# Values by pairs of heads in every step, and diagonals on ScalarE, in a dense attention core

**Trace summary.** One profiled execution on the slowest core, in us unless ns is written; L12 is line 12 of the kernel. 1 busy time (PEld: TensorE's weight loads), 2 busy tenths in 40 slices (PEclk: granted clock), 3 DMA queues, 4 the chain that ended last, 5 costly groups with the idle time before them and its releaser, 6 DMA issues. The chain is left out here.

```text
span 717.9 us, 13405 instructions
## 1 busy us (share of the span) xinstructions
PE 669.9 (93%) x4608; PEld 583.6 (81%) x4608; DVE 373.9 (52%) x882; ACT 278.8 (39%) x571; POOL 209.2 (29%) x212
## 2 busy tenths in 40 slices
PE   4999889999989999899999999999999989899997
PEld 2456869979969999866777889999998687778886
DVE  6765530353464335657887565325345768766011
ACT  4311421451334543453555423353522535454222
POOL 2833000131102443120753017363451036330000
PEclk9999999999999999999999999999999999999999
DMA  3702154190063653258864145887722798620632
GB/s 104 170 8 53 30 143 107 50 212 1 4 183 104 181 146 82 58 117 215 243 187 85 21 129 168 211 186 173 170 28 51 176 229 232 156 56 2 150 110 71
DMA packets 90283, 86.20 MB, mean 120 GB/s; under 512 B 21601, under 2 KB 78132, under 8 KB 90216
## 3 DMA queue, kind: packets, MB, share of 16 engines
q1 hardware_dynamic: 79064, 70.16, 37.2%
q0 software_dynamic: 9872, 14.40, 10.6%
q10 hardware_dynamic: 1296, 0.98, 0.5%
HBM read 61.28 MB, written 24.35 MB: 119 GB/s over the span
## 5 line engine op out<-in xcount | busy, mean ns | idle before, releaser
L2551 POOL DMA_INDIRECT sum_scratch<-area,f_row_index x45 | 70.7, 1572 | 107.8 <-DVE area L2458 86.4
L2198 PE MATMUL psum<-w,area 128*112 128x192 f32 (+1 forms) x576 | 96.4, 326 | 0.0
L2198 PEld LDWEIGHTS psum<-w,area 128*112 128x112 f32 (+1 forms) x576 | 93.5, 184 | 0.0
L300 PE MATMUL psum<-ident 128*128 128x128 f32 x702 | 87.2, 277 | 3.4 <-PEq L1367 1.3
L300 PEld LDWEIGHTS psum<-ident 128*128 128x128 f32 x702 | 82.7, 192 | 7.1 <-issue 5.8
L2326 DVE TENSOR_TENSOR q_parts<-w,q_parts 128x1536 fp32r<-128x1536 f32 x15 | 26.4, 1759 | 78.4 <-ACT q_parts L2254 78.3
L900 DVE TENSOR_REDUCE neg_max<-psum 128x4 f32<-128x1024 f32 x48 | 58.6, 1221 | 15.1 <-PE psum L798 14.3
L948 POOL TENSOR_TENSOR shift<-ident,neg_max 128x256 fp32r<-128x256 f32 x48 | 38.1, 793 | 64.4 <-DVE neg_max L900 54.7
L810 PE MATMUL psum<-q_parts,k_parts 128*128 128x256 f32 x192 | 52.5, 306 | 0.2
L811 PE MATMUL psum<-shift,ones_r 128*128 128x256 f32 x192 | 48.5, 285 | 0.0
L2282 ACT ACTIVATE area<-psum,b 128x384 f32<-128x384 f32 x48 | 27.9, 582 | 49.2 <-PE psum L2182 49.2
(11 more groups left out here) (286 smaller groups left out, 1383.2 us busy)
## 6 DMA issues: line engine op xcount, KB each, us to landing
w<-in_f_w_dram SPq DMA_DIRECT2D x32, 576.0 KB, 4.6
w<-in_f_w_dram SPq DMA_DIRECT2D x16, 384.0 KB, 5.1
w<-in_f_w_dram SPq DMA_DIRECT2D x32, 192.0 KB, 5.7
q_parts<-q_scratch SPq DMA_DIRECT2D x32, 192.0 KB, 3.6
q_scratch<-area SPq DMA_DIRECT2D x18, 192.0 KB, 2.3
q_parts<-q_scratch SPq DMA_DIRECT2D x32, 96.0 KB, 2.9
k_parts<-k_scratch SPq DMA_DIRECT2D x42, 64.0 KB, 3.5
sorted_scratch<-zeros POOLq DMA_DIRECT2D x1, 2412.0 KB, 16.4
```

What stands on the lines that cost most here:

```text
L300: pe.matmul(net.psum[:, bank, 0:P], net.ident[:, :], net.ident[:, :], start=True, stop=True)
L2198: ins = pe.matmul(out, x.hidden[:, fc, R * c:R * (c + 1)], net.w2[:, b, fc, :], start=(fc == 0), stop=(fc == FCH - 1))
L2551: pool.indirect_dma_start(net.sum_dram[:, :], bass.IndirectOffsetOnAxis(ap=row_index[0:size, b, c:c + 1], axis=0), x.y[0:size, b, c, :], N ...
```

**Old kernel.**

| what | before |
|---|---|
| median of 3 runs | 723.55 us (721.57 to 728.97) |
| the profiled execution's own time | 719.72 us |
| its span | 717.9 us |
| TensorE busy in the span | 669.9 us (93%) |
| VectorE busy | 373.9 us (52%) |
| ScalarE busy | 278.8 us (39%) |
| GpSimd busy | 209.2 us (29%) |
| granted TensorE clock | 0.997 |
| row maxima, L900 | 48 of 1221 ns |
| GpSimd's diagonals, L948 | 48 of 793 ns |
| ScalarE's exponentials into one of the buffers, L869 | 64 of 595 ns |

**Computes.**

```python
attn = jnp.einsum('bqc,bkc->bqk', q * SCALE, k)
...
attn = (attn.reshape(-1, H, W, H, W) + rel_h[:, :, :, :, None] + rel_w[:, :, :, None, :]).reshape(-1, N, N)
attn = jax.nn.softmax(attn, axis=-1)
out = jnp.einsum('bqk,bkc->bqc', attn, v)
```

**Modification.** The values of one pair of heads are summed in every step (`mix_pair`), three steps behind the pair's `look`, in place of those of four heads in every even step. The transposes stay in the odd steps. The diagonals of each pair's first head are written by ScalarE, as two activations that scale the identity by the negated maximum of a row, between the exponentials of the two heads of the pair before; VectorE no longer writes any.

```diff
@@ -552,7 +552,7 @@
     v_set = sem(tag + "_v_set")
     looked, scored, mixed_ps, turned = (sem(f"{tag}_{n}") for n in ("looked", "scored", "mixed_psum", "turned"))
     max_ready, shift_ready = sem(tag + "_max_ready"), sem(tag + "_shift_ready")
-    shift_by_vector = sem(tag + "_shift_by_vector")
+    shift_by_scalar = sem(tag + "_shift_by_scalar")
     exp_done, mix_sb = sem(tag + "_exp_done"), sem(tag + "_mix_chan")
     mixed_sb = sem(tag + "_mixed_sbuf")
     own = sem(tag + "_core_chain")
@@ -737,6 +737,10 @@
         g = s // 2 - 2
         return (i, g) if g >= 0 else (i - 1, g + GROUPS)
 
+    def pair_at(i, s):
+
+        return (i, s - 3) if s >= 3 else (i - 1, s - 3 + PAIRS)
+
     net.clear_retired()
     with nc.Block(no_gpsimd_drain=True) as block:
         @block.sync
@@ -802,7 +806,7 @@
             def score(n, s):
                 need(pe, exp_done, 2 * (n - 1))
                 for b in range(2):
-                    pe.wait_ge((shift_by_vector, shift_ready)[b], n + 1)
+                    pe.wait_ge((shift_by_scalar, shift_ready)[b], n + 1)
                     h = 2 * s + b
                     for k in range(2):
                         out = ps[:, 2 + 2 * (s % 2) + b, IMG_TOK * k:IMG_TOK * (k + 1)].rearrange("p (c t) -> p c t", c=2)
@@ -827,47 +831,58 @@
 
                     pe.wait_ge(k_sb, 4)
                     pe.wait_ge(v_sb, 4)
-                if not peeled or s >= 4:
+                if not peeled or s >= 3:
+                    mix_pair(*pair_at(i, s))
+                if s % 2 == 1 and (not peeled or s >= 5):
                     j, g = quad_at(i, s)
-                    if s % 2 == 0:
-                        mix_quad(j, g)
-                    else:
-                        turn(j * GROUPS + g)
+                    turn(j * GROUPS + g)
                 if not peeled or s >= 1:
                     score(i * PAIRS + (s - 1), (s - 1) % PAIRS)
 
-            def mix_quad(j, g):
-                if g < 2:
-                    pe.wait_ge(v_set, 2 * j + (g + 1))
-                need(pe, mix_sb, j * GROUPS + g)
-                for h in range(GH * g, GH * (g + 1)):
+            def mix_pair(j, t):
+                g = t // 2
+                if t % 2 == 0:
+                    if g < 2:
+                        pe.wait_ge(v_set, 2 * j + (g + 1))
+                    need(pe, mix_sb, j * GROUPS + g)
+                for h in range(2 * t, 2 * t + 2):
                     pe.wait_ge(exp_done, j * HEADS + (h + 1))
                     for k in range(2):
                         ins = pe.matmul(ps[32 * (h % 4):32 * (h % 4 + 1), 6, 0:IMG_TOK], net.v_stage[:, k, h, :],
                                         net.probs_t[h // 2 % 3][:, h % 2, k, :], start=(k == 0), stop=(k == 1))
-                ins.then_inc(mixed_ps, 1)
+                if t % 2 == 1:
+                    ins.then_inc(mixed_ps, 1)
 
             project_tensor(pe)
             for _ in all_steps(pe, step):
                 pass
             last = IMGS * PAIRS
-            mix_quad(IMGS - 1, GROUPS - 2)
+            mix_pair(IMGS - 1, PAIRS - 3)
             score(last - 1, PAIRS - 1)
             turn(IMGS * GROUPS - 2)
-            mix_quad(IMGS - 1, GROUPS - 1)
+            mix_pair(IMGS - 1, PAIRS - 2)
+            mix_pair(IMGS - 1, PAIRS - 1)
             keep_busy(net, pe, BEFORE_TURN, bank=0)
             turn(IMGS * GROUPS - 1)
             keep_busy(net, pe, BEHIND_CORE, bank=0)
 
         @block.scalar
         def _(act):
-            def exponential(n, s, free):
-
-                need(act, mixed_ps, free)
-                for b in range(2):
-                    act.wait_ge(scored, 2 * n + (b + 1))
-                    act.activation(net.probs_t[s % 3][:, b, :, :].rearrange("p k t -> p (k t)"),
-                                   ps[:, 2 + 2 * (s % 2) + b, :], ACT.Exp).then_inc(exp_done, 1)
+            def diagonals(n, s):
+                act.wait_ge(max_ready, n + 1)
+                need(act, scored, 2 * (n - 1))
+                for c in range(2):
+                    ins = act.activation(net.shift[:, s % 2, 0, c, :], net.ident[:, :], ACT.Copy,
+                                         scale=net.neg_max[:, 2 * s, c:c + 1])
+                ins.then_inc(shift_by_scalar, 1)
+
+            def exponential(n, s, free, b):
+
+                if b == 0:
+                    need(act, mixed_ps, free)
+                act.wait_ge(scored, 2 * n + (b + 1))
+                act.activation(net.probs_t[s % 3][:, b, :, :].rearrange("p k t -> p (k t)"),
+                               ps[:, 2 + 2 * (s % 2) + b, :], ACT.Exp).then_inc(exp_done, 1)
 
             def take_mix(quad):
                 act.wait_ge(mixed_ps, quad + 1)
@@ -879,14 +894,19 @@
                 if s % 2 == 0 and (not early or s >= 4):
                     j, g = quad_at(i, s)
                     take_mix(j * GROUPS + g)
+                before = i * PAIRS + (s - 1), (s - 1) % PAIRS, i * GROUPS + (s - 2) // 2
                 if not early or s >= 1:
-                    exponential(i * PAIRS + (s - 1), (s - 1) % PAIRS, i * GROUPS + (s - 2) // 2)
+                    exponential(*before, 0)
+                diagonals(i * PAIRS + s, s)
+                if not early or s >= 1:
+                    exponential(*before, 1)
 
             project_scalar(act)
             for _ in all_steps(act, step):
                 pass
             take_mix(IMGS * GROUPS - 2)
-            exponential(IMGS * PAIRS - 1, PAIRS - 1, IMGS * GROUPS - 1)
+            for b in range(2):
+                exponential(IMGS * PAIRS - 1, PAIRS - 1, IMGS * GROUPS - 1, b)
             take_mix(IMGS * GROUPS - 1)
 
         @block.vector
@@ -899,9 +919,6 @@
                 most = net.neg_max[:, 2 * s:2 * s + 2, :]
                 ins = dve.tensor_reduce(most, ps[:, 0:2, :].rearrange("p b (c k) -> p (b c) k", c=2), AX_X, ALU.max, negate=True)
                 ins.then_inc(max_ready, 1)
-                dve.wait_ge(max_ready, n + 1)
-                need(dve, scored, 2 * (n - 1))
-                dve.tensor_tensor(*shift_of(n, s, 0)).then_inc(shift_by_vector, 1)
 
             def finish(i, g):
 
```

**Estimate beforehand.** The prediction took each attention step as bounded by the longer of TensorE's work and the look-to-maximum-to-next-look loop; 22 odd steps x 0.85 = +19 us, less 2 us for waits absorbed, gave 740 us, range 732 to 747.

**Effect.** The kernel now needs 1.4% more time.

The changed kernel takes 732.66 us (median of 4 runs, 732.2 to 733.96) against 722.56 us (4 runs, 720.54 to 728.97) for the kernel before: ratio 1.0141, 95% interval 1.0095 to 1.0188. It is slower by about 10 us (7 to 14 by the interval). The profiled executions took 732.2 and 719.72 us, with spans of 730.4 and 717.9 us.

A forecast was written before the change was run, and what follows sets the result against it.

The forecast's parts named there:

- Half the heads don't cost half the time: TensorE's values in the attention cores: each head runs four records in a row, so a pair costs a quad's 1.02 us.
- The odd step pays about 0.85 us: Odd attention step: gains 1.02 us of values and about 0.2 us for narrow columns, less a 0.35 us wait.
- The even step stays near 2.7 us: Even attention step, limited by TensorE: with a pair costing what a quad did, its length stays near 2.7 us.
- 2 us for waits absorbed: Deduction from the forecast rise of 19 us in the attention cores: 2 us taken off for waits absorbed.
- VectorE's relief saves little: Attention cores: ScalarE writing the diagonals relieves VectorE, but saves little while TensorE is the limit.
- The other side, 718.5 us: Attention cores, if two heads took half the time: both steps near 2.25 us, 24 x 0.2 = 5 us less.

**Why the prediction was right in its mechanism and too large in its sum.**

**The cause.** Summing the values of two heads in every step costs TensorE as much per step as summing those of four heads in every other step did: 1.00 us for two heads, 1.02 us for four. Each head's products go to a group of 32 columns of the array, and with two heads two of the four groups stand idle. With the values by pairs alone, and the diagonals left on VectorE, the kernel took 733.42 us, 1.81% more than before (1.48% to 2.14%); with ScalarE's diagonals alone 722.24 us, 0.27% more. When the two heads' products were spread over all four groups of 32 columns, the values took 0.57 us of TensorE in place of 1.00 us, and the kernel 718.05 us (the sum over the keys was left incomplete in that layout).

**The outcome.** The prediction gave 740 us, range 732 to 747. The measured 732.66 us lies only 0.7 us above the lower end: the direction and the mechanism held, but the forecast rise of 17 us is outside the measured interval of 7 to 14 us. Two terms, judged below, make most of the difference.

**Half the heads don't cost half the time: held.** The prediction read this from the starts of the records and from the length of an f32 record on the whole array. The pace says the same as the length: the 192 whole-array records that it cited keep TensorE busy for 43.1 us, 0.22 us each. Each column group runs its records in a row, about 0.22 us apart: four in a row take 1.00 to 1.02 us whether two groups or four are at work, two in a row 0.57 us. The Trainium skill, "TensorEngine Tiling (Array Packing)", section Key Properties, says that different tiles can load weights and multiply in parallel. The traces agree, with 16 records on four groups in 1.02 us and 8 on two in 1.00 us: the groups left idle gave the others nothing.

**The odd step pays about 0.85 us: held.** The step without values took 1.95 us and now takes 2.79 us, +0.84 us. The values, up to the start of the transposes, add 0.99 us; the change to narrow columns and back adds 0.10 us ahead of them and 0.06 us behind the transposes, where the prediction had about 0.2 us; and about 0.3 us of waiting for the maximum is gone, where it had 0.35 us.

**The even step stays near 2.7 us: the first mis-sized term.** The step that had held the four heads fell from 2.74 to 2.62 us. In the kernel before, TensorE had idled ahead of the even step's look, and weight load and product then began together: from look to values took 0.66 us. With no idle time the first weights are loaded ahead of the product, and it takes 0.57 us. The weight load and the look, first in the kernel before and then in the changed one:

```profile
366.41 0.53 PEld L798 LDWEIGHTS psum<-k_parts,q_parts 128*128 128x128 f32 x4 [0.65 <-DVE neg_max L900]
366.42 0.73 PE L798 MATMUL psum<-k_parts,q_parts 128*128 128x256 f32 x4 [0.45 <-DMA k_parts<-k_scratch]
```

```profile
386.14 0.55 PEld L802 LDWEIGHTS psum<-k_parts,q_parts 128*128 128x128 f32 x4
386.25 0.64 PE L802 MATMUL psum<-k_parts,q_parts 128*128 128x256 f32 x4
```

So two steps lost 0.70 us (4.70 to 5.40), not 0.85 us: over 22 of them 15 us and not 19.

**2 us for waits absorbed: the second mis-sized term.** Between the first and the last maximum of a core, the two cores grew by 6.32 us (54.43 to 60.75) and 4.62 us (56.41 to 61.03), 10.94 us in all. From the first maximum of the third image to the last one they grew by 3.85 and 3.30 us, 5.5 and 4.7 times 0.70 us. From the core's start to the third image they grew by only 2.47 us (28.63 to 31.10) and 1.32 us (30.07 to 31.39), where five paying odd steps would make 3.5 us each. The rest, about 3.2 us, met waits that the kernel before already had there; with the clock taken out (next paragraph) it is about 4 us. In the second image of the kernel before, VectorE's diagonals took 0.85 us each, beside GpSimd's, against 0.43 us in the fourth image, and two steps took 5.0 to 5.4 us; at the third image TensorE waited for keys (0.45 us in the first core, 1.62 us in the second). ScalarE's diagonals with the old quads removed the first wait, and loads filled the place: the second image of the first core took 15.46 us, against 15.55 us before. So the first two images have a second floor not far below the kernel before. With quads and ScalarE's diagonals, or with pairs spread over four groups, the first core came to its third image after 28.6 and 29.0 us (28.63 before) and the second core after 28.0 and 28.7 us (30.07 before), with a wait for keys at the third image of the first core each time. What sets the time of those loads was not tested.

**The clock in the first image.** In the profile of the changed kernel TensorE's granted clock was 0.50, its lower level of 1.2 GHz, from about 342 to 345.5 us, behind 1.3 us of idle time and about 1.2 us of work; its score records then started 0.21 us apart and not 0.12. Between the second and the third maximum of the first core 2.68 us passed there, against 2.12 us in the kernel before, whose clock stayed at 1.00 (2.4 GHz). In the second core the clock fell in both kernels, which cost about 0.9 us in the changed one and 0.6 us in the one before. So some 0.8 us of the 10.94 us are the clock's. In the profile with pairs alone it stayed at 1.00 through both cores, behind 1.7 us of idle time in the same place, and two steps took 5.41 us there too: the clock does not make the slowdown. What makes it fall in one profile and not in another was not tested.

The prediction's sum, 19 us less 2, was thus 17 us where 10 us were measured. With 0.70 us for two steps and 3 to 4 us absorbed the same sum comes to 11 or 12 us. That lies within the measured interval of 7 to 14 us; in a second series of 19 runs the kernel before had a median of 720.9 us and not 722.56, which would make the rise 12 us.

**VectorE's relief saves little: held.** VectorE lost 21.7 us of busy time and won nothing: with pairs and VectorE's diagonals kept the kernel took 733.42 us, with ScalarE's 732.66 us. TensorE sets the steps, and VectorE only waits longer for each look.

**The other side, 718.5 us, with its condition.** The prediction gave 718.5 us and 4.5 us for two steps if two heads took half the time. Spread over four groups the values of two heads do take about half (0.57 us), and it came to 4.56 us and 718.05 us. The price of two steps was right; that the total agrees within 0.5 us is in part luck, for the prediction took 5 us from 723.55 us and the spread kernel measured 2.9 us less than the 720.9 us of the kernel before in its own series. The condition does not hold for the layout of this change.

**What to carry to other kernels.**

When products on narrow column groups run side by side, the time of a batch here was the longest row of records in one group, not the number of records: 16 records on four groups took 1.02 us, 8 on two groups 1.00 us, 8 on four groups 0.57 us. Splitting the batch in two saved nothing, because each half filled only two of the four groups. Read it from the starts of the records: those of different groups start together, those of one group follow each other. And a pipeline that alternates a long and a short step is evened out only by work that can be divided; moving work off an engine that waits for another one is worth nothing until the other one gets faster: with ScalarE's diagonals alone the kernel took 722.24 us against 720.9 us.

**What the runs showed of the hardware.**

VectorE and GpSimd write their diagonals at nearly the same time, and the one that starts first keeps its own time while the other is stretched. The timeline of the kernel before has both orders:

```profile
365.85 0.61 POOL L948 TENSOR_TENSOR shift<-ident,neg_max 128x256 fp32r<-128x256 f32 x1 [0.51 <-DVE neg_max L900]
365.90 0.85 DVE L904 TENSOR_TENSOR shift<-ident,neg_max 128x256 fp32r<-128x256 f32 x1
...
368.96 0.42 DVE L904 TENSOR_TENSOR shift<-ident,neg_max 128x256 fp32r<-128x256 f32 x1
369.00 0.86 POOL L948 TENSOR_TENSOR shift<-ident,neg_max 128x256 fp32r<-128x256 f32 x1 [2.53 <-PE psum L811]
```

A start of 0.04 or 0.05 us ahead decides whether it is VectorE (0.42 or 0.85 us) or GpSimd (0.61 or 0.86 us) that waits. With the diagonals of the first head on ScalarE, GpSimd's took 613 ns on average and ScalarE's two 391 ns each, with no such stretch. The Trainium skill, "SBUF — State Buffer", section "SBUF: two separate sides", describes the port pair that VectorE and GpSimd share as an exclusive lock: between a VectorE instruction with two inputs in SBUF, as here, and a GpSimd one that reads SBUF, whichever starts first has it for its whole duration, and the other is blocked. The two orders above agree with it as to who waits. The two together last 0.90 us (365.85 to 366.75, 368.96 to 369.86), a little less than their own times one behind the other (0.42 and 0.61, 1.03 us).
